# One exponential instruction per pair of heads, read from two neighbouring PSUM banks, in the last steps of an attention kernel

## The chip, the cores and the metric

The kernel runs on one core of a Trainium2 chip. The metric is the device time of one launch in microseconds (us); lower is better. Five engines work side by side and meet through semaphores: PE (TensorE, matmuls), ACT (ScalarE, the exponentials here), DVE (VectorE), POOL (GpSimd) and SP (DMA queues). Matmuls write into PSUM, which the kernel uses as eight banks of 128 partitions by 512 fp32 values.

## The reference

One transformer layer on x of shape (2, 1024, 256), fp32, with 16 heads of 16 features and a conditioning vector that shifts and scales both layer norms:

```
xn = layernorm(x) * (1 + scale_a) + shift_a
q, k, v = xn @ wq + bq, xn @ wk + bk, xn @ wv + bv        # 16 heads of 16
attn = softmax(q k^T / 4)                                  # over 1024 keys
x = x + (attn @ v) @ wo + bo
xn = layernorm(x) * (1 + scale_f) + shift_f
out = x + gelu(xn @ w1 + b1) @ w2 + b2                     # 1024 hidden features
```

## The kernel before

**Attention.** Heads are taken in 16 pairs, eight per batch element. For each pair there are eight *units*, which find the row maxima of 128 queries (matmul L750, `M`, read by DVE at L1030), and eight *steps*, which take 128 keys against all 1024 queries. A step has four score matmuls `E` of 512 queries each (L762), numbered j = 2 * half + head: j = 1, 0 are both heads of the first half of the queries, j = 3, 2 of the second, and they are issued in the order 1, 0, 3, 2 (`SCORE_ORDER`). ACT turns each into exponentials in SBUF (`exponentials`, L874). Two steps later four matmuls against the values (L778, `PV`) add the step to the sums `S` of the pair, which hold one bank through eight steps. ACT copies the sums out at the end (L912), PE transposes them (L688, `out`), and the quotient is taken on POOL or DVE.

**The order.** All engines run through the same loop over s from -13 to 127. Pass s issues the maxima of unit s + 13, the scores `E` of step s + 2 and the values `PV` of step s. From s = 115 on no maxima are left; the scores end with s = 125. In such a pass PE's order is E(j=1), E(j=0), PV, E(j=3), E(j=2), then side work. Side work in these passes: the transpose `turn` of the last maxima (s = 115), three early pieces `H` of the hidden layer of token group 0, six matmuls each (L742, s = 116, 118, 120), and `out` of pair 14 (s = 120). After the loop stands `tail_work`: the last `out`, the rest of the output projection, the second layer norm's transposes `N` (L717, read by ACT at L869), and the feed-forward layer (L742), with GELU on ACT (L882).

**The banks.** Which bank an item gets is worked out by `plan()` before any instruction is written. It walks through PE's order with rough clocks, keeps for each bank the time `free` at which it expects it to be read out, and gives each item the bank that is free first:

```
n = min((m for m in free if m in banks), key=lambda m: free[m])
clock["pe"] = max(clock["pe"], min(free[n], HELD))
bank[item], before[item] = n, last[n]
...
if item in early_hidden:
    free[bank[item]] += 50.0
```

The early `H` items keep their banks until ACT takes their GELU after the loop, so 50 us are added. On the chip, a matmul into a bank waits until the bank's last item, `before[item]`, has been read (`bank_free`): for an `E` that is the semaphore `act_done`, which ACT raises when the exponential has ended. PE takes its instructions in order, so what stands behind such a wait waits too.

**The waits of ACT.** An exponential waits for its scores (`act_psum`), and the first of each pass also for the values matmuls of three steps earlier (`pv_step`), since the exponentials rotate through three buffers.

Of the kernel before, what the change touches and what calls it, by code (L numbers as in the profile page):

```python
# [7 lines left out]
ACT = mybir.ActivationFunctionType  # L8
# [14 lines left out]
def layer_program(nc, x, cond, ln1_w, ln1_b, ln2_w, ln2_b, wq, bq, wk, bk, wv, bv, wo, bo,  # L23
# [16 lines left out]
    STEPS = PAIRS * TB  # L40
    LEAD = 13
    AHEAD = 2
    PROBS = AHEAD + 1
    FULLS = 4

    SCORE_ORDER = (1, 0, 3, 2)
    M_ORDER = (0, 1, 2, 3)
    TURN_AT = 4
    SCALE = float(HD) ** -0.5
# [5 lines left out]
    with ExitStack() as ctx:  # L55
# [3 lines left out]
        def sem(name):  # L59
            return ctx.enter_context(nc.semaphore(name))  # L60
# [42 lines left out]
        with ExitStack() as first_use:  # L103
            def sb1(name, shape, dt):
                return first_use.enter_context(nc.sbuf_tensor(name, shape, dt))
# [3 lines left out]
            probs = sb1("probs", [P, PROBS, 4, 512], F32)  # L109
# [23 lines left out]
        psum = ctx.enter_context(nc.psum_tensor("psum", [P, 8, 512], F32))  # L133
# [15 lines left out]
        act_psum, act_done = sem("act_psum"), sem("act_done")  # L149
# [76 lines left out]
        bank, before, place = {}, {}, {}  # L226
# [5 lines left out]
        def in_halves(s):  # L232


            return s % TB != 0 and not any(piece[0] in "QKOANV" for piece in side_work[s]) and s + LEAD < STEPS


        sums_after = {}
        for p in range(PAIRS - 1):
# [3 lines left out]
        def sequence(s):  # L243

            unit, step = s + LEAD, s + AHEAD
            maxima, scores = unit < STEPS, 0 <= step < STEPS
            line = []

            fill = []
            if s < 0:
                weighing = []
                if scores:
                    fill = [(2, 256), (4, 256)]
                elif not side_work[s] and s not in turned_in:
                    fill = [(4, 512)]
            elif s % TB == 0:
                weighing = [(2, slice(0, 512))]
            elif in_halves(s):  # L260
                weighing = [(2, slice(0, 256)), (4, slice(256, 512))]
            else:
                weighing = [(2, slice(0, 512))]
            for couple in range(4):
                line += [("PV", queries) for at, queries in weighing if at == couple]
                line += [("Z", n) for at, n in fill if at == couple]
                if couple == TURN_AT and s in turned_in:
                    line.append("turn")
                if maxima:
                    line.append(("M", M_ORDER[couple]))  # L270
                if scores:
                    line.append(("E", couple))
            line += [("PV", queries) for at, queries in weighing if at == 4]
            line += [("Z", n) for at, n in fill if at == 4]
            if TURN_AT == 4 and s in turned_in:
                line.append("turn")
            line.append("W")
            return line

        def reader(item):  # L280
            if item[0] == "H":
                return "hidden"

            return "vector" if item[0] in ON_VECTOR + ("M",) or item == ("out", PAIRS - 1, 0) else "scalar"

        def plan():

            free, last = {n: 0.0 for n in range(8)}, {n: None for n in range(8)}
            clock = {"pe": 0.0, "scalar": 0.0, "vector": 0.0, "hidden": 0.0}

            def visit(piece, cost, banks=range(8)):
                item, i = piece[:-1], piece[-1]
                if i == 0:
# [3 lines that stand above are left out]
                    free[n], last[n] = HELD, item  # L297
                clock["pe"] += cost
                if i == PIECES.get(item[0], 1) - 1:
                    who = reader(item)  # L300
                    if item[0] not in "MS":
                        place[item] = len(order[who]) + 1
                        order[who].append(item)
                    start = max(clock["pe"] + FILL, clock[who])
                    clock[who] = start + (0.0 if who == "hidden" else READ.get(item[0], 0.6))
                    free[bank[item]] = start + READ.get(item[0], 0.6) + BACK
                    if item in early_hidden:

                        free[bank[item]] += 50.0

            for n, piece in enumerate(head_work):

                visit(piece, 0.4, range(4) if n < DC else (0, 1, 2, 3, 5, 6))
            for s in range(-LEAD, STEPS):
                unit, step, seen = s + LEAD, s + AHEAD, 0
                banks = range(7) if s < 0 else range(8)
                for token in sequence(s):
                    if token[0] == "PV":
                        if s % TB == 0 and token[1].start == 0:

                            visit(("S", s // TB, 0), 0.0)
                            free[bank["S", s // TB]] = HELD
                        clock["pe"] += 0.1 + 0.9 * (token[1].stop - token[1].start) / 512.0
                    elif token[0] == "Z":
                        clock["pe"] += 0.2 + 0.9 * token[1] / 512.0
                    elif token == "turn":
                        visit(turned_in[s] + (0,), 0.4, banks)
                    elif token == "W":
                        for piece in side_work[s]:
                            visit(piece, 0.9 if piece[0] in "QKVO" else 0.5, banks)  # L330
                    else:
                        kind, couple = token
                        if kind == "M":
                            visit(("M", unit) + divmod(couple, 2) + (0,), 0.13, banks)
                        else:
                            visit(("E", step, SCORE_ORDER[couple], 0), 0.13, banks)
                            seen += 1
                    if s in sums_after and (seen == sums_after[s][1] or token == "W" and seen < sums_after[s][1]):
                        free[bank["S", sums_after[s][0]]] = clock["pe"] + 1.2
                        seen += 4  # L340
            free[bank["S", PAIRS - 1]] = clock["pe"] + 1.0
            for piece in tail_work:
                visit(piece, {"H": 1.4, "Y": 0.7}.get(piece[0], 0.6))

        plan()

        def finished(item):
# [15 lines left out]
        def closed_in(work, who):  # L363
            return [piece[:-1] for piece in work
                    if piece[-1] == PIECES[piece[0]] - 1 and reader(piece) == who]
# [461 lines left out]
        def _(act):  # L827
# [44 lines left out]
            def exponentials(step, j):  # L872
                act.wait_ge(act_psum, place["E", step, j])
                nc.scalar.activation(probs[:, step % PROBS, j, :], psum[:, bank["E", step, j], :], ACT.Exp,  # L874
                                     scale=SCALE).then_inc(act_done, 1)

            def gelu(tg, f):
                n = tg * FC + f
                act.wait_ge(hid_psum, n + 1)
                if n >= 4:  # L880
                    act.wait_ge(hid_ready, n - 3)
                nc.scalar.activation(hid_full[:, n % 4, :], psum[:, bank["H", tg, f], :], ACT.Gelu,  # L882
                                     bias=cols[:, B1 + f:B1 + f + 1]).then_inc(hid_full_ready, 1)
# [30 lines left out]
            for s in range(-LEAD, STEPS):  # L914
                step, done = s + AHEAD, 0
                if PROBS <= step < STEPS:

                    act.wait_ge(pv_step, step - PROBS + 1)
                for token in sequence(s):
                    if token == "turn":  # L920
                        if reader(turned_in[s]) == "scalar":
                            read_bank(turned_in[s])
                    elif token[0] == "E":
                        exponentials(step, SCORE_ORDER[token[1]])
                        done += 1
                        if s in sums_after and done == sums_after[s][1]:
                            take_sums(sums_after[s][0])
                if s in sums_after and done < sums_after[s][1]:
                    take_sums(sums_after[s][0])
                for item in closed_in(side_work[s], "scalar"):  # L930
                    read_bank(item)
# [221 lines left out]
```

## Time and profile before

| | |
|---|---|
| time, median of 3 runs | 514.45 us (514.21 to 514.7) |
| the profiled execution, its own time | 512.31 us |
| its span | 510.3 us |
| mean granted TensorE clock | 0.999 of full speed |
| busy: PE, DVE, ACT, POOL | 99%, 79%, 68%, 31% |

The busy time of an engine is its share of the span. PE's 99% does not say that PE works at its peak: matmuls overlap, and their ends are modelled. PEld is PE's loading of weights, which goes on beside matmuls; an idle stretch of PEld with a releaser is where a matmul's wait shows.

### The profile page before, as it was taken

The page shows a single profiled execution, that of the slowest core. Times are in us where ns is not written, and L with a number is a line of the kernel's source. Part 1 is how long each engine was busy: PE and PEld are TensorE (multiplying, and loading weights), DVE is VectorE, ACT ScalarE, POOL GpSimd, SP SyncE. Part 2 cuts the span into 40 slices and gives each one's busy share as a digit, 9 for nine tenths or more (in the row PEclk, how much of TensorE's full clock was granted, in tenths as well). Part 3 has the DMA queues.
Part 4 walks back from the last instruction along what each step waited for, and adds up shares of the span by engine and source line. Part 5 has one row for each costly group of instructions (what it writes and reads, how often), then busy time and mean ns, then how long its engine had stood idle before and what let it go on. Part 6 is the DMA issues. An engine that isn't in the chain of part 4 may idle for free.

```text
span 510.3 us, 9583 instructions
## 1 busy us (share of the span) xinstructions
PE 504.0 (99%) x3712; PEld 253.8 (50%) x3712; DVE 401.6 (79%) x741; ACT 345.0 (68%) x631; POOL 157.8 (31%) x148
## 2 busy tenths in 40 slices
PE   8999999999999999999999999999999999999997
PEld 4665353333333333333334443333334379898987
DVE  7457789999999999999989899999980067566271
ACT  2443358888888889889886778999888851413040
POOL 3052900202013572020725808821120701830000
PEclk9999999999999999999999999999999999999999
DMA  8278000505225044052253505050000000101011
GB/s 276 66 109 129 22 1 2 62 3 63 33 33 63 11 56 62 3 63 32 34 90 140 62 2 63 3 64 0 2 2 2 0 1 2 41 1 42 0 43 41
DMA packets 12560, 21.99 MB, mean 43 GB/s; under 512 B 2274, under 2 KB 8964, under 8 KB 12036
## 3 DMA queue, kind: packets, MB, share of 16 engines
q1 hardware_dynamic: 11564, 20.14, 23.7%
q10 hardware_dynamic: 952, 1.25, 0.8%
q8 instruction: 29, 0.48, 0.4%
q14 instruction: 15, 0.12, 0.1%
HBM read 6.57 MB, written 2.10 MB: 17 GB/s over the span
## 4 chain that ended last, share of the span: by engine, by line
PE 98%; ACT 1%; issue 0%; DVE 0%; ACTq 0%
PE psum L778 26%; PE psum L750 23%; PE psum L742 18%; PE psum L762 11%; PE psum L664 6%; PE psum L709 3%; PE psum L675 3%; PE psum L615 2%; PE psum L688 2%; PE psum L698 1%; PE psum L653 1%; PE psum L717 1%; PE psum L630 1%; PE psum L682 1%; ACT probs L874 0%
## 5 line engine op out<-in xcount | busy, mean ns | idle before, releaser
L1030 DVE TENSOR_REDUCE neg_half<-psum 128x1 f32<-128x512 f32 x512 | 316.7, 681 | 21.9 <-PE psum L750 21.0
L874 ACT ACTIVATE probs<-psum 128x512 f32<-128x512 f32 x512 | 278.4, 598 | 45.5 <-PE psum L762 39.5
L762 PE MATMUL psum<-stack 49*128 49x512 f32 x512 | 185.4, 452 | 0.1
L750 PE MATMUL psum<-stack 48*128 48x512 f32 x512 | 179.9, 445 | 0.0
L778 PE MATMUL psum<-probs,v_sb 128*17 128x256 f32 (+1 forms) x1688 | 151.3, 430 | 0.2 <-ACT probs L874 0.2
L750 PEld LDWEIGHTS psum<-stack 48*128 48x128 f32 x512 | 73.3, 185 | 108.2 <-ACT probs L874 47.4
L762 PEld LDWEIGHTS psum<-stack 49*128 49x128 f32 x512 | 75.1, 184 | 15.1 <-ACT probs L874 10.1
L778 PEld LDWEIGHTS psum<-probs,v_sb 128*17 128x17 f32 x1688 | 28.0, 95 | 73.7 <-ACT probs L874 62.0
L544 POOL TENSOR_TENSOR rsum<-wq_sb,minus_one 128x16 f32<-128x16 f32 x8 | 23.3, 2911 | 117.8 <-ACT wq_sb L862 117.8
L882 ACT ACTIVATE hid_full<-psum,cols 128x512 f32<-128x512 f32 x32 | 21.7, 690 | 51.4 <-PE psum L742 51.4
L742 PE MATMUL psum<-w_high,stack 128*128 128x256 f32 x256 | 46.9, 283 | 0.0
L544 POOL TENSOR_TENSOR rsum<-wk_sb,minus_one 128x16 f32<-128x16 f32 x7 | 20.3, 2907 | 81.6 <-ACT wk_sb L862 81.6
L742 PE MATMUL psum<-xn_of,w_high 128*128 128x512 f32 x128 | 41.1, 402 | 0.0
L742 PEld LDWEIGHTS psum<-w_high,stack 128*128 128x128 f32 x256 | 40.3, 192 | 0.2
L742 PE MATMUL psum<-w_low,stack 128*128 128x256 f32 x128 | 36.2, 283 | 0.0
L1068 DVE TENSOR_TENSOR x_sb<-psum,x_sb 128x256 f32<-128x256 f32 x16 | 6.0, 425 | 29.9 <-PE psum L742 29.9
L742 PEld LDWEIGHTS psum<-xn_of,w_high 128*128 128x128 f32 x128 | 23.5, 188 | 5.4 <-issue 0.5
L1106 DVE TENSOR_TENSOR stack<-hid_full,stack 128x512 fp32r<-128x512 f32 x32 | 24.8, 775 | 1.1
L742 PE MATMUL psum<-xn_of,w_low 128*128 128x512 f32 x64 | 25.2, 394 | 0.0
L742 PEld LDWEIGHTS psum<-w_low,stack 128*128 128x128 f32 x128 | 24.6, 192 | 0.2
L1104 DVE CAST stack<-hid_full 128x512 fp32r<-128x512 f32 x32 | 15.7, 490 | 9.3 <-ACT hid_full L882 9.3
L1054 DVE RECIPROCAL rsum<-psum 128x16 f32<-128x16 f32 x1 | 0.3, 258 | 27.9 <-PE psum L688 27.9
(89 smaller groups left out, 399.4 us busy)
## 6 DMA issues: line engine op xcount, KB each, us to landing
stack<-parts SPq DMA_DIRECT2D x90, 128.0 KB, 4.4
w_sb<-in_L_cond_w SPq DMA_DIRECT2D x2, 1024.0 KB, 6.5
out_dram<-x_sb SPq DMA_DIRECT2D x8, 256.0 KB, 2.2
x_sb<-in_x SPq DMA_DIRECT2D x3, 512.0 KB, 7.2
stack<-parts SPq DMA_DIRECT2D x9, 64.0 KB, 2.5
x_sb<-in_x ACTq DMA_DIRECT2D x1, 512.0 KB, 3.7
attn<-in_L_cond_wt_attn ACTq DMA_DIRECT2D x1, 512.0 KB, 6.4
attn<-in_L_cond_wt_ffn SPq DMA_DIRECT2D x1, 512.0 KB, 8.3
```

What stands on the lines that cost most here:

```text
L544: nc.gpsimd.tensor_tensor(rs, sums_sb[p % 2][:, :, :, HD], minus_one[:, :, :], ALU.pow).then_inc(rsum_ready, 1)
L664: mm = nc.tensor.matmul(to, (wq_sb if kind == "Q" else wk_sb)[:, piece, feats], xn_t[:, piece, tokens], start=(piece == 0), stop=(piece == ...
L675: last = nc.tensor.matmul(to[:, piece * D:(piece + 1) * D], xn_t[:, k, token:token + P], wv_sb[:, k, :], start=(k == 0), stop=(k == DC - 1))
L742: mm = nc.tensor.matmul(to, w[a], act[b], start=first and i == 0, stop=last and i == 2)
L750: nc.tensor.matmul(psum[:, bank["M", unit, side, h], :], stack_side(p, h, KS, 0)[:, qc * P:(qc + 1) * P], stack_side(p, h, KS, 1)[:, side ...
L762: nc.tensor.matmul(psum[:, bank["E", step, j], :], stack_side(p, h, KS + 1, 1)[:, kc * P:(kc + 1) * P], queries[:, half, :, :], start=True ...
L778: last = nc.tensor.matmul(psum[32 * j:32 * j + VW, bank["S", p], queries], v_sb[:, b, kc, c * (H // DC) + head + j % 2, :], probs[:, step ...
L874: nc.scalar.activation(probs[:, step % PROBS, j, :], psum[:, bank["E", step, j], :], ACT.Exp, scale=SCALE).then_inc(act_done, 1)
L882: nc.scalar.activation(hid_full[:, n % 4, :], psum[:, bank["H", tg, f], :], ACT.Gelu, bias=cols[:, B1 + f:B1 + f + 1]).then_inc(hid_full_r ...
L1030: nc.vector.tensor_reduce(neg_half[:, p % 2, side, TB * h + qc:TB * h + qc + 1], psum[:, bank["M", unit, side, h], :], axis=AX_X, op=ALU.m ...
L1104: nc.vector.tensor_copy(hid_high[:, f, :], hid_full[:, n % 4, :]).then_inc(hid_high_ready, 1)
L1106: nc.vector.tensor_tensor(hid_low[:, f, :], hid_full[:, n % 4, :], hid_high[:, f, :], ALU.subtract).then_inc(hid_ready, 1)
```

## The change

In the passes from s = 115 on (`together(s)`), ACT takes the exponentials of j = 1 and j = 0 in one instruction of 1024 values per partition, and those of j = 3 and j = 2 in another (`both_exponentials`). The instruction reads two banks as one range, so both scores have to stand in neighbouring banks, the even j in the lower one (the first of the two read) and the odd j in the upper. The planner therefore picks a pair of neighbours: the n for which the later of `free[n]` and `free[n + 1]` is earliest. The semaphore `act_done` rises by two when the whole instruction ends. The planner's cost of an exponential stays 0.48.

```
+        def together(s):
+
+            return s + LEAD >= STEPS
...
                         else:
-                            visit(("E", step, SCORE_ORDER[couple], 0), 0.13, banks)
+                            if together(s) and couple % 2 == 0:
+
+                                n = min(range(7), key=lambda m: max(free[m], free[m + 1]))
+                                side_by_side = (n, n + 1)
+                            j = SCORE_ORDER[couple]
+                            visit(("E", step, j, 0), 0.13, (side_by_side[j % 2],) if together(s) else banks)
...
+            def both_exponentials(step, half):
+                act.wait_ge(act_psum, place["E", step, 2 * half])
+                first = bank["E", step, 2 * half]
+                nc.scalar.activation(probs[:, step % PROBS, 2 * half:2 * half + 2, :], psum[:, first:first + 2, :],
+                                     ACT.Exp, scale=SCALE).then_inc(act_done, 2)
...
-                        exponentials(step, SCORE_ORDER[token[1]])
+                        if not together(s):
+                            exponentials(step, SCORE_ORDER[token[1]])
+                        elif token[1] % 2:
+                            both_exponentials(step, token[1] // 2)
```

On ACT, from the last pass of pair 13 to the first GELUs, the program of before has this (probs are the exponentials, out_t the sums, wk_sb and wq_sb the place where the sums of a pair wait for their division):

```order
L862 COPY wk_sb<-psum 128x272
L874 ACTIVATE probs<-psum 128x512 x26
L912 COPY out_t<-psum 128x512
L874 ACTIVATE probs<-psum 128x512 x6
L862 COPY wq_sb<-psum 128x272
L874 ACTIVATE probs<-psum 128x512 x20
L912 COPY out_t<-psum 128x512
L882 ACT_TABLE_LOAD
```

The changed program has this in the same place:

```order
L871 COPY wk_sb<-psum 128x272
L883 ACTIVATE probs<-psum 128x512 x8
L889 ACTIVATE probs<-psum 128x1024 x9
L927 COPY out_t<-psum 128x512
L889 ACTIVATE probs<-psum 128x1024 x3
L871 COPY wq_sb<-psum 128x272
L889 ACTIVATE probs<-psum 128x1024 x10
L927 COPY out_t<-psum 128x512
L897 ACT_TABLE_LOAD
```

44 exponentials of 512 values (18, 6 and 20 of them) have become 22 of 1024; the copies stand between the same scores as before.

PE's order of matmuls does not change at all; its banks and the semaphores it waits for do. In the tail, the sixteen transposes `N` of token groups 2 and 3 stood like this:

```order
L717 MATMUL psum<-ident,xn_t 128x128 [waits xhat2_ready,hid_full_ready]
L717 MATMUL psum<-ident,xn_t 128x128 x3
L717 MATMUL psum<-ident,xn_t 128x128 [waits xhat2_ready,hid_full_ready]
L717 MATMUL psum<-ident,xn_t 128x128 x3
L717 MATMUL psum<-ident,xn_t 128x128 [waits xhat2_ready,act_done]
L717 MATMUL psum<-ident,xn_t 128x128 x3
L717 MATMUL psum<-ident,xn_t 128x128 [waits xhat2_ready,act_done]
L717 MATMUL psum<-ident,xn_t 128x128 x3
```

And now:

```order
L726 MATMUL psum<-ident,xn_t 128x128 [waits xhat2_ready,hid_full_ready]
L726 MATMUL psum<-ident,xn_t 128x128 x3
L726 MATMUL psum<-ident,xn_t 128x128 [waits xhat2_ready,hid_full_ready]
L726 MATMUL psum<-ident,xn_t 128x128 x3
L726 MATMUL psum<-ident,xn_t 128x128 [waits xhat2_ready,hid_full_ready]
L726 MATMUL psum<-ident,xn_t 128x128 x3
L726 MATMUL psum<-ident,xn_t 128x128 [waits xhat2_ready,act_done]
L726 MATMUL psum<-ident,xn_t 128x128 x3
```

The third group of four no longer waits for ACT's read of an earlier `N` (`act_done`), but for an early GELU (`hid_full_ready`).

## Rows read from the trace of the kernel before

**Rows 1.** The page: busy time of each engine, and the chain that ended last.

```profile
PE 504.0 (99%) x3712; PEld 253.8 (50%) x3712; DVE 401.6 (79%) x741; ACT 345.0 (68%) x631; POOL 157.8 (31%) x148
...
PE 98%; ACT 1%; issue 0%; DVE 0%; ACTq 0%
```

**Rows 2.** Busy time by stretch; columns: stretch, length, busy us of each engine (instructions), clock, DMA.

```profile
core 0: us, PE busy (x) PEld busy (x) DVE busy (x) ACT busy (x) POOL busy (x), PEclk, DMA share, GB/s
380.28:386.92 6.64, 6.64 (x43) 2.43 (x43) 0.62 (x3) 5.19 (x10) 0.00 (x0) 1.00 0.02 4
386.92:396.92 10.00, 9.93 (x56) 4.26 (x57) 0.00 (x0) 8.06 (x17) 0.83 (x1) 1.00 0.00 0
396.92:407.69 10.77, 10.58 (x69) 3.04 (x67) 0.00 (x0) 10.23 (x20) 8.21 (x10) 1.00 0.00 0
```

**Rows 3.** PE's timeline, last passes: start us, length us, engine, line, operation, count, idle before.

```profile
396.49 0.50 PE L762 MATMUL psum<-stack 49*128 49x512 f32 x2
396.92 1.05 PE L778 MATMUL psum<-probs,v_sb 128*17 128x512 f32 x8
397.90 0.81 PE L762 MATMUL psum<-stack 49*128 49x512 f32 x4
398.64 1.05 PE L778 MATMUL psum<-probs,v_sb 128*17 128x512 f32 x8
399.63 1.41 PE L762 MATMUL psum<-stack 49*128 49x512 f32 x4
...
407.69 1.05 PE L778 MATMUL psum<-probs,v_sb 128*17 128x512 f32 x8 [0.19 <-ACT probs L874]
409.54 0.30 PE L688 MATMUL psum<-ident,out_t 128*128 128x128 f32 x1 [0.80 <-ACT out_t L912]
```

**Rows 4.** ACT's timeline of the same passes.

```profile
397.08 1.09 ACT L874 ACTIVATE probs<-psum 128x512 f32<-128x512 f32 x2 [1.12 <-PE psum L762]
398.43 9.20 ACT L874 ACTIVATE probs<-psum 128x512 f32<-128x512 f32 x18 [0.27 <-PE psum L762]
408.81 0.59 ACT L912 COPY out_t<-psum 128x512 f32<-128x512 f32 x1 [1.17 <-PE psum L778]
```

**Rows 5.** One exponential of that run, and the weight load that waited for it.

```profile
399.40 0.60 ACT L874 ACTIVATE probs<-psum 128x512 f32<-128x512 f32 x1
...
400.06 0.18 PEld L762 LDWEIGHTS psum<-stack 49*128 49x128 f32 x1 [0.24 <-ACT probs L874]
```

**Rows 6.** ACT's groups by shape: count, busy us, mean ns of one, idle before.

```profile
L874 ACT ACTIVATE probs<-psum 128x512 f32<-128x512 f32 x512 | 278.4, 598 | 45.5 <-PE psum L762 39.5
L912 ACT COPY out_t<-psum 128x512 f32<-128x512 f32 x16 | 9.3, 581 | 1.2 <-PE psum L778 1.2
L862 ACT COPY wq_sb<-psum 128x272 f32<-128x272 f32 x8 | 3.1, 392 | 0.0
L903 ACT ACTIVATE std<-eps_col 128x1 f32<-128x1 f32 x1 | 0.2, 203 | 0.0
```

**Rows 7.** ACT's timeline, two passes earlier in the stretch without maxima.

```profile
385.95 1.08 ACT L874 ACTIVATE probs<-psum 128x512 f32<-128x512 f32 x2 [1.01 <-PE psum L762]
387.30 3.05 ACT L874 ACTIVATE probs<-psum 128x512 f32<-128x512 f32 x6 [0.27 <-PE psum L762]
```

**Rows 8.** Timeline of the tail's transposes N, their reads, and the next matmuls.

```profile
433.41 1.04 PE L717 MATMUL psum<-ident,xn_t 128*128 128x128 f32 x8
434.05 2.30 ACT L869 ACTIVATE full<-psum,mod_add,mod_mul 128x512 f32<-128x512 f32 x3 [8.38 <-PE psum L717]
434.88 0.42 PEld L717 LDWEIGHTS psum<-ident,xn_t 128*128 128x128 f32 x4 [0.67 <-ACT full L869]
434.88 1.32 PE L717 MATMUL psum<-ident,xn_t 128*128 128x128 f32 x8 [0.43 <-ACT full L869]
435.54 0.42 PEld L717 LDWEIGHTS psum<-ident,xn_t 128*128 128x128 f32 x4 [0.25 <-ACT full L869]
435.93 0.19 PEld L742 LDWEIGHTS psum<-w_high,stack 128*128 128x128 f32 x1
```

**Rows 9.** Waits from 409.54 to the end, in which PE or PEld waited.

```profile
PEld psum L688 <- issue: 1.7, 1, 1.7
PEld psum L717 <- ACT full L869: 0.9, 2, 0.7
PE psum L688 <- ACT out_t L912: 0.8, 1, 0.8
PE psum L717 <- ACT full L869: 0.4, 1, 0.4
```

**Rows 10.** Busy time by stretch at the end of the span; columns as in Rows 2.

```profile
504.00:508.00 4.00, 3.19 (x27) 2.99 (x25) 1.50 (x4) 0.00 (x0) 0.00 (x0) 1.00 0.03 10
508.00:511.00 3.00, 0.00 (x0) 0.00 (x0) 0.00 (x0) 0.00 (x0) 0.00 (x0) 0.68 0.48 161
```

## The prediction

> **What bounds the kernel now.** I read the page's busy shares and its chain first: PE is busy for 99% of the span and the chain that ended last is PE for 98% [rows 1]. So an edit on ACT counts only where it makes PE wait, or stop waiting. Then the stretches by time: the passes without maxima lie between 380.28 and 407.69 us. In the first part, with the three pieces H, ACT has gaps (8.06 of 10.00 us busy); in the last 10.77 us it has almost none (10.23 busy) [rows 2]. Then the timelines. A group of eight L778 records is the PV of one pass. The PV at 396.92 is that of s = 121, the last one, at 407.69, that of s = 127, so the scores at 396.49 are the first of step 123 and the rest up to 127 follow [rows 3]. ACT runs their 20 exponentials from 397.08 to 398.43 + 9.20 = 407.63 with one gap of 0.27 in the profile's row [rows 4]; the last PV starts 0.06 later, and then the chain goes over the copy of the sums and the transposes at 409.54 into the tail. ACT sets the pace there: 18 exponentials in 9.20 us, less the 0.60 of the last, are (9.20 - 0.60) / 17 = 0.51 us each, gaps behind short PE delays included. PE's scores and PV of step 123 to 127 run just ahead of it.
>
> **What the change gives ACT.** 44 exponentials become 22 of double length. No row shows one of 1024 values. From below: an exponential of 512 takes 598 ns and one of a single value 203 ns, so 512 values more cost (598 - 203) / 511 * 512 = 396 ns, and one of 1024 takes 0.99 us. The two copies give the same slope: (581 - 392) / 240 = 0.79 ns a value, hence 1.00 us. From above: two instructions in sequence, 0.60 + 0.49 = 1.09 us, which is the length of the rows with x2 [rows 4, 6]. I take 1.02, near the slopes, since they are measured on the same engine and nothing shows that the second bank costs anything. So a fused instruction is worth at most 0.10 and in my value 0.07 us, if it runs without a new wait.
>
> **What the change takes away: a bank.** I followed `plan()` through both programs. Before, in passes 121 to 125, the three early H hold banks 2, 1 and 0, the sums of pair 15 hold 7, and each of the four scores of a step has a bank to itself (j = 1, 0, 3, 2 in banks 3, 5, 6, 4). Score j of a step waits only for exponential j of the step before, and PE runs up to four scores ahead. After, the H hold 1, 2 and 4 and the sums hold 0. Banks 3, 5, 6, 7 are left, but 3 has no free neighbour. The only neighbours are 5, 6 and 6, 7, and both contain 6. So from step 123 on the scores j = 1, 0 stand in 6, 5 and j = 3, 2 in 7, 6. The second pair can't be complete before the first has been read, nor the next first pair before the second. PE and ACT, which overlapped, now take turns, ten times (five steps, two pairs each).
>
> One turn: the matmul into bank 6 follows the end of the exponential by 400.06 - (399.40 + 0.60) = 0.06, I take 0.05 as the times are rounded [rows 5]. From the matmul's start to ACT's start there are 397.08 - 396.49 = 0.59 for the first exponential of a pass and 398.43 - 397.90 = 0.53 for a later one, 0.56 in the mean [rows 3, 4]. The two matmuls of a pair stand in one row with 0.50 for both, so the second comes with the first. Then 1.02 for the exponential. Sum 1.63 us a turn. PV, 397.90 - 396.92 = 0.98 before the next score can start [rows 3], lies in the first turn's exponential of 1.02 and costs nothing.
>
> Ten turns less one release: 16.3 - 0.05 = 16.25 us from the first score of step 123 to the end of the last exponential. Before, it was 407.63 - 396.49 = 11.14 [rows 3, 4]. **Term 1: +5.1 us.** What comes after the last exponential (PV, copy, transposes) is the same.
>
> **Steps 117 to 122.** Here the plan finds disjoint pairs (5, 4 and 7, 6, repeated for steps 118 to 121), so two fused instructions can alternate. PE has the H pieces, ACT waited for scores by 1.01 and 0.27 [rows 7], and PE is what is late. A fused instruction starts with the second score, which came with the first, and ends 0.07 earlier than the second of two did. The first score's bank is free 0.42 later than before (1.02 against 0.60), but its next user comes after PV and the other pair. For step 122 the second score still waits for the copy of pair 14's sums in bank 3; the copy comes a little earlier. **Term 2: -0.05 us.**
>
> **The tail.** PE waits there only twice besides the known start: for ACT's read of the transposes N, 0.67 and 0.25 [rows 8, 9]. The shifted banks change that. Before, the third and the fourth N used the banks of the first and the second. Now the third uses the bank of an early H, free for long, and only the fourth waits for the first N's read. The third can follow at once, and the fourth starts where the third did, at 434.88 instead of 435.54 [rows 8]. PE finds no other wait up to the end [rows 9], so this stays. **Term 3: -0.65 us.**
>
> **Sum.** 5.1 - 0.05 - 0.65 = +4.4 us. The profiled execution would go from 512.31 to 516.7. It lies 2.1 us under the median of the three runs; the shift is the same for both, so 514.45 + 4.4 = 518.8 us.
>
> **Rivals.** A measurement of this kernel can tell a change of about 0.2%, 1.0 us.
>
> (a) *Forecast: the shared bank makes PE and ACT take turns.* 0.80, 518.8 us. Its own range: the exponential at 0.99 or 1.09 gives -0.3 or +0.7 over ten turns; the latency at 0.53 or 0.59 throughout gives 0.3 either way; term 3 might not appear, +0.65. That is 518.2 to 520.5.
>
> (b) *The turns don't end last, and the change gains.* It would need the round trip to hide behind something, or four banks in two separate pairs. Then ACT's pace decides: 10 * (0.60 + 0.49 - 1.02) = 0.7 faster, with term 3 gives 513.1. It decides from the point where scores of the next pair are ready when a fused exponential ends. For it: ACT is 10.23 of 10.77 us busy, so a cheaper ACT is felt. Against it: bank 6 is in both pairs, and nothing else in the row covers 0.61 us of handing over. 0.07. The Trainium skill (ScalarE: Activation LUTs, What ACT_TABLE_LOAD costs) supports this side: it gives an ACTIVATE with immediate scale and bias a fixed cost of 186 ns beside 0.833 ns a value, and says that instructions in sequence overlap by about 93 ns. By that page a fused one would take an estimated 1.04 us and save some 93 ns a pair, an estimate of 0.9 us over ten pairs; in turns, a fused one of 1.04 would make the shift 4.6 and not 4.4.
>
> (c) *TensorE's clock falls.* In the last passes PE would work about 5 * (0.98 + 0.43 + 0.43) = 9.2 of 16.3 us, with a stop in each turn. In every stretch here the granted clock was 1.00, also with PE busy 3.19 of 4.00 us; it was lower only in the last stretch, 0.68, after PE had stopped [rows 2, 10]. At the lower of its two levels, 1.2 instead of 2.4 GHz, a PV would take 1.96, past the exponential, and delay five second pairs by 0.9 each, and 512 columns would take 0.2 us more in ten turns: +6.6, with 4.4 gives 525. 0.05. The Trainium skill (TensorE: Matmul & The Clock Gate, A second HAM failure mode: psum-queue depth-cycling) describes such a case: a matmul kernel that cycled through PSUM banks stood idle so often between groups that its clock swung between both levels. The trace here shows no such swing.
>
> (d) *An exponential over two banks is dearer than two single ones.* Each 0.1 us above 1.09 adds 1.0; at 1.2 the result is 520.6. Nothing in the profile shows a price for it. 0.08.
>
> **Range and chances.** 517.4 to 521.0 holds (a) with its bounds and most of (d); (b) and (c) are left out. Faster by over 0.2%: 0.06; within: 0.03; slower: 0.91.
>
> **What the new profile would show.** Exponentials of 1024 values at 0.99 to 1.09 us. In the last ten, starts 1.6 us apart, with ACT idle about 0.6 before each, released by PE's scores, and PEld at the scores idle for ACT ten times. The PV of s = 121 at about 396.9 as before, the transposes of 409.54 at about 414.6, PE's waits at N down from two to one short one, and the clock at 1.00. The forecast is wrong if the fused instructions in the last passes start less than 1.2 us apart, or if they do so and the tail makes up for it.

## The result and the profile after

The changed kernel takes 522.25 us (median of 4 runs, 521.29 to 523.52) against 514.33 (median of 4). The ratio is given as 1.0173, with a 95% interval of 1.0145 to 1.0202, which is 8.9 us slower; the two medians lie 7.9 us apart. A fall of the clock just after the start, which some executions of these kernels have, makes them about 1.9 us longer (last section), so a median of few runs also depends on how many of them have it. The forecast was 4.4 us slower and 518.8 us; the time lies above its range, 517.4 to 521.0.

The page of the changed kernel (busy time in 40 slices, and the granted clock of the same slices) already shows a place that before had not:

```profile
span 520.7 us, 9572 instructions
...
PE   8999999999999999999999999999999799999997
PEld 4565453333333333333334433333333169898987
...
PEclk9999999999999999999999999999999599999999
...
L889 ACT ACTIVATE probs<-psum 128x1024 f32<-128x1024 f32 x22 | 22.1, 1026 | 14.0 <-PE psum L771 13.9
```

In the 32nd slice PE is busy for 7 tenths and the clock stands at 5 tenths. The last row is the new instruction: 1026 ns each, close to the 1.02 us that was taken, but 14 us of ACT's idle time now stand before 22 of them. A table by stretch (columns as in [rows 2]) tells where the clock went:

```profile
398.28:404.80 6.52, 4.44 (x25) 1.36 (x24) 0.00 (x0) 3.88 (x4) 6.44 (x7) 0.97 0.00 0
404.80:418.40 13.60, 10.91 (x44) 2.34 (x44) 0.00 (x0) 6.06 (x7) 2.21 (x4) 0.51 0.00 0
418.40:420.60 2.20, 1.41 (x12) 0.15 (x9) 0.00 (x0) 1.01 (x3) 0.00 (x0) 1.00 0.00 0
```

From 398.28, the first score of step 123, PE worked 4.44 of 6.52 us, where before it worked 10.58 of 10.77 [rows 2]. Then the clock was at half, 1.2 GHz, for 13.6 us. ACT's timeline of the last passes answers to [rows 4]:

```profile
398.92 1.03 ACT L889 ACTIVATE probs<-psum 128x1024 f32<-128x1024 f32 x1 [1.13 <-PE psum L771]
400.59 1.02 ACT L889 ACTIVATE probs<-psum 128x1024 f32<-128x1024 f32 x1 [0.64 <-PE psum L771]
402.32 1.02 ACT L889 ACTIVATE probs<-psum 128x1024 f32<-128x1024 f32 x1 [0.71 <-PE psum L771]
403.99 1.02 ACT L889 ACTIVATE probs<-psum 128x1024 f32<-128x1024 f32 x1 [0.65 <-PE psum L771]
406.01 1.02 ACT L889 ACTIVATE probs<-psum 128x1024 f32<-128x1024 f32 x1 [1.00 <-PE psum L771]
408.55 1.02 ACT L889 ACTIVATE probs<-psum 128x1024 f32<-128x1024 f32 x1 [1.51 <-PE psum L771]
410.57 1.03 ACT L889 ACTIVATE probs<-psum 128x1024 f32<-128x1024 f32 x1 [1.00 <-PE psum L771]
...
419.88 0.59 ACT L927 COPY out_t<-psum 128x512 f32<-128x512 f32 x1 [1.17 <-PE psum L787]
```

The instructions no longer follow each other: ACT waits for PE before every one. At full clock the starts are 1.67 and 1.73 us apart, at half clock 2.02 and 2.54. PE's side, answering to [rows 3]:

```profile
399.69 0.81 PE L771 MATMUL psum<-stack 49*128 49x512 f32 x2
401.67 0.51 PE L771 MATMUL psum<-stack 49*128 49x512 f32 x2 [1.17 <-ACT probs L889]
402.10 1.05 PE L787 MATMUL psum<-probs,v_sb 128*17 128x512 f32 x8
403.08 0.81 PE L771 MATMUL psum<-stack 49*128 49x512 f32 x2
405.07 0.79 PE L771 MATMUL psum<-stack 49*128 49x512 f32 x2 [1.17 <-ACT probs L889]
405.79 1.91 PE L787 MATMUL psum<-probs,v_sb 128*17 128x512 f32 x8
407.63 0.79 PE L771 MATMUL psum<-stack 49*128 49x512 f32 x2
409.63 0.80 PE L771 MATMUL psum<-stack 49*128 49x512 f32 x2 [1.21 <-ACT probs L889]
```

PE stands still for 1.17 us once a pass, released by ACT; before, its longest stop in these passes was the 0.19 at 407.69 [rows 3]. At half clock PV takes 1.91 instead of 1.05 us, longer than the exponential beside it, and the scores of the second pair come behind it.

For comparisons between kernels the span is cut at ACT's last three copies of sums (`out_t`, pairs 13, 14 and 15). Before they start at 372.95, 392.00 and 408.81, after at 374.57, 393.81 and 419.88. That gives stretch A (13 to 14), B (14 to 15, with most of the last passes) and C (15 to the end of the span): before 19.05, 16.81, 101.49; after 19.24, 26.07, 100.82. Sum of the differences: +0.19 + 9.26 - 0.67 = +8.8 us, close to the 8.9 of the ratio. What lies ahead of stretch A differs by 1.6 us between these two profiles, from the start-up, and in other runs too of kernels that are the same there (last section); it is left out.

### The profile page after: what moved, and what is told of

Read it like the earlier page. It is cut to its first block, busy times and chain, and to the rows that moved or that the text cites. A ratio compares the mean times of both kernels' runs of the same rounds, so it can differ in the third digit from the quotient of the medians.

```text
span 520.7 us, 9572 instructions
## 1 busy us (share of the span) xinstructions
PE 509.5 (98%) x3712; PEld 254.7 (49%) x3712; DVE 401.8 (77%) x741; ACT 344.7 (66%) x609; POOL 158.1 (30%) x148
## 3 DMA queue, kind: packets, MB, share of 16 engines
q10 hardware_dynamic: 952, 1.25, 0.8%
## 4 chain that ended last, share of the span: by engine, by line
PE 96%; DMA 1%; ACT 1%; SPq 1%; issue 0%; DVE 0%; ACTq 0%
PE psum L787 27%; PE psum L759 23%; PE psum L751 18%; PE psum L771 11%; PE psum L673 6%; PE psum L718 3%; PE psum L684 3%; PE psum L697 2%; PE psum L624 1%; DMA full<-in_L_cond_bv 1%; PE psum L662 1%; PE psum L707 1%; PE psum L726 1%; ACT probs L889 1%; PE psum L691 1%; SPq L451 1%
## 5 line engine op out<-in xcount | busy, mean ns | idle before, releaser
L883 ACT ACTIVATE probs<-psum 128x512 f32<-128x512 f32 x468 | 256.0, 598 | 41.0 <-PE psum L771 35.4
L771 PE MATMUL psum<-stack 49*128 49x512 f32 x512 | 187.5, 460 | 4.8 <-ACT probs L889 4.8
L787 PE MATMUL psum<-probs,v_sb 128*17 128x256 f32 (+1 forms) x1688 | 154.1, 437 | 0.0
L889 ACT ACTIVATE probs<-psum 128x1024 f32<-128x1024 f32 x22 | 22.1, 1026 | 14.0 <-PE psum L771 13.9
## 6 DMA issues: line engine op xcount, KB each, us to landing
x_sb<-in_x SPq DMA_DIRECT2D x3, 512.0 KB, 7.0
x_sb<-in_x ACTq DMA_DIRECT2D x1, 512.0 KB, 3.7
attn<-in_L_cond_wt_attn ACTq DMA_DIRECT2D x1, 512.0 KB, 6.3
attn<-in_L_cond_wt_ffn SPq DMA_DIRECT2D x1, 512.0 KB, 7.8
```

Source lines behind the costliest of these rows:

```text
L771: nc.tensor.matmul(psum[:, bank["E", step, j], :], stack_side(p, h, KS + 1, 1)[:, kc * P:(kc + 1) * P], queries[:, half, :, :], start=True ...
L787: last = nc.tensor.matmul(psum[32 * j:32 * j + VW, bank["S", p], queries], v_sb[:, b, kc, c * (H // DC) + head + j % 2, :], probs[:, step ...
L889: nc.scalar.activation(probs[:, step % PROBS, 2 * half:2 * half + 2, :], psum[:, first:first + 2, :], ACT.Exp, scale=SCALE).then_inc(act_d ...
```

## The experiments

Nine kernels, all of which compute the reference in full.

**The changed kernel with disjoint pairs.** The banks are set by hand; the third early H moves one pass later.

```
-            spread(STEPS - LEAD + 1 + 2 * f, 1, ...)
+            spread(STEPS - LEAD + 1 + 2 * f + f // 2, 1, ...)
...
+            own = {("H", 0, 0): (1,), ("H", 0, 1): (2,), ("H", 0, 2): (0,), ("S", 15): (3,), ("out", 14, 0): (0,)}
...
+                banks = own.get(item, banks)
...
-                                n = min(range(7), key=...)
+                                n = min(range(7), key=...) if s == 115 else 4 + couple
```

> The fused exponentials stay in all passes from 115 on, but the banks are set by hand so that from step 118 on the pairs are 5, 4 and 7, 6, without a shared bank (early H in 1, 2, 0, the sums of pair 15 in 3, out of pair 14 in 0; to make that possible the third early H moves from pass 120 to 121). Theory 1 (the shared bank makes PE and ACT take turns, and the idle PE then loses its clock): no turns, no fall; about 0.6 us gained by the shorter pairs and 0.4 by the moved H, so 0.5 to 1.5 us faster than before, about 513.3, with the clock at 1.00 over the last passes. Theory 2 (an instruction over two banks is dear in itself or disturbs PE's writes): still several us slower than before, up to 522.

Measured: 512.75 us (12 runs) against 513.88 (23 runs), ratio 0.9995 (0.9980 to 1.0010). The loss is gone. Of the gain that was expected, 0.5 to 1.5 us, the runs show nothing clear. Stretches A, B, C: 19.20, 16.28, 101.47, in sum 0.4 us shorter than before. ACT's timeline has its fused instructions in runs again, the clock is 1.00:

```profile
398.67 1.02 ACT L892 ACTIVATE probs<-psum 128x1024 f32<-128x1024 f32 x1 [1.02 <-PE psum L774]
400.06 3.77 ACT L892 ACTIVATE probs<-psum 128x1024 f32<-128x1024 f32 x4 [0.37 <-PE psum L774]
404.10 2.86 ACT L892 ACTIVATE probs<-psum 128x1024 f32<-128x1024 f32 x3 [0.26 <-PE psum L774]
```

Within a run they are (3.77 - 1.02) / 3 = 0.92 us apart. One instruction over two banks takes 1.02 us, less than two single ones in sequence (1.09), so rival (d) is out.

**The same banks with single exponentials**, the control.

```
-                        if not together(s):
-                            exponentials(step, SCORE_ORDER[token[1]])
-                        elif token[1] % 2:
-                            both_exponentials(step, token[1] // 2)
+                        exponentials(step, SCORE_ORDER[token[1]])
```

> The same banks and the same moved H as the kernel with two disjoint pairs, but ACT takes 44 single exponentials as before. Control for it: the difference of the two is the fused instruction alone. Theory 1: about 513.9, so 0.5 us slower than the one with fused instructions and 0.4 faster than before. Theory 2 (fused instructions dear): faster than the fused one by several us.

Measured: 512.52 us, ratio to before 0.9989 (0.9974 to 1.0004). A, B, C: 19.13, 16.39, 101.53. In A and B the fused version is 19.20 + 16.28 against 19.13 + 16.39, 0.04 us apart: the fused instruction as such is worth nothing here, not the expected 0.5. That part of the expectation missed. The 0.3 us under before came with the moved H and the banks.

**The changed kernel's banks with single exponentials.** The edit is the one above, on the changed kernel.

> The changed kernel's banks, with bank 6 in both pairs, but 44 single exponentials. Theory 1: bank 6 still makes the second pair wait for the first one's exponential in it, only that this is the first of two singles going one way and the second the other; about 3.1 us a pass against 3.3 with fused ones, +4.2 us by turns alone, -0.7 in the tail, and the clock most likely falls too, +3 to +4: 517.5 to 522. Theory 2 (the fused instruction is what costs): about as before, 514.

Measured: 522.43 us, ratio 1.0182 (1.0160 to 1.0204), the same as the changed kernel and 0.4 above the expected range. A, B, C: 19.12, 25.60, 100.84. Without a single fused instruction 8.2 of the 8.8 us are there, with the same fall of the clock:

```profile
396.60:404.80 8.20, 6.46 (x40) 2.64 (x36) 0.00 (x0) 5.88 (x13) 5.86 (x6) 1.00 0.00 0
404.80:418.40 13.60, 10.65 (x40) 2.32 (x44) 0.00 (x0) 6.53 (x14) 3.15 (x5) 0.52 0.00 0
```

It is the choice of banks that costs, not the instruction that asked for it.

**The changed kernel with a fill for PE.** One matmul more, whose result nobody reads, into the free bank 3 of passes 121 to 124.

```
                             score_exp(step, SCORE_ORDER[couple])
+                            if 121 <= s < 125 and couple == 3:
+                                nc.tensor.matmul(psum[:, 3, 0:512], out_t[:, 0:P], out_t[:, 0:512], start=True, stop=True)
```

> The changed kernel with one more matmul of 512 columns, whose result nobody reads, into the free bank 3 behind the last score of passes 121 to 124, where PE stands idle for over 1 us. Theory 1 with the clock as its second half: the clock stays at 1.00, the turns stay 1.65 us, and the time falls from 522.3 to about 518 (turns +5.1, tail -0.7 over before). Rival (the clock's fall costs nothing that matters, and the 8 us are all due to waits): no faster than 522, or slower by the fill.

Measured: 517.8 us, ratio 1.0094 (1.0072 to 1.0117), so 4.8 us slower than before by the ratio. A, B, C: 19.20, 22.57, 100.83, in sum 5.3 us longer than before and 3.5 shorter than the changed kernel, by adding work. (The two ratios would make it 4.1, but they contain the start-up, which the stretches leave out.) The clock stayed at 1.00 and the turns remained:

```profile
396.60:404.80 8.20, 7.96 (x39) 2.28 (x38) 0.00 (x0) 4.78 (x5) 8.12 (x10) 1.00 0.00 0
404.80:418.40 13.60, 12.38 (x69) 5.21 (x66) 1.66 (x4) 8.99 (x11) 0.62 (x1) 1.00 0.00 0
```

```profile
399.01 1.02 ACT L891 ACTIVATE probs<-psum 128x1024 f32<-128x1024 f32 x1 [0.65 <-PE psum L771]
400.73 1.02 ACT L891 ACTIVATE probs<-psum 128x1024 f32<-128x1024 f32 x1 [0.70 <-PE psum L771]
402.40 1.02 ACT L891 ACTIVATE probs<-psum 128x1024 f32<-128x1024 f32 x1 [0.65 <-PE psum L771]
...
412.58 1.02 ACT L891 ACTIVATE probs<-psum 128x1024 f32<-128x1024 f32 x1 [0.65 <-PE psum L771]
```

The starts are 1.72 and 1.67 us apart in turn, as in the changed kernel before its clock fell, and a pass takes (412.58 - 399.01) / 4 = 3.39 us. This separates the two costs: turns alone lengthen B by 22.57 - 16.81 = 5.8 us, and the half clock by another 26.07 - 22.57 = 3.5.

**The kernel before, with free banks for the third and fourth N.**

```
+            own = {("N", 3, 0): (1,), ("N", 3, 1): (0,)}
...
+                banks = own.get(item, banks)
```

> The kernel before with one thing changed: the third and the fourth transposes N of the tail get the banks of the second and third early H, free for long, and no longer wait for ACT's reads. Theory: the waits of 0.67 and 0.25 us at these transposes vanish and nothing else changes, so 0.9 us from the transpose at 409.5 to the end, 99.8 instead of 100.8 us. Rival: the time comes back at a later wait in the tail (the splits on POOL or ACT's GELUs come last), and the stretch stays 100.8.

Measured: 511.56 us (11 runs) against 513.14 (34 runs), ratio 0.9974 (0.9957 to 0.9990). A and B are 19.04 and 16.80, as before; C is 100.55 instead of 101.49, 0.94 us shorter, as large as the two waits. PE has no wait of [rows 9] for L869 left, and none in their place.

**The changed kernel with two early H.** Its own planner, untouched; the third H opens the tail.

```
-        early_hidden = [("H", 0, f) for f in range(3)]
+        early_hidden = [("H", 0, f) for f in range(2)]
...
-        for f in range(3):
+        for f in range(2):
...
-        tail_work = (pieces(("out", PAIRS - 1, 0)) + hidden(0, 3) + ...
+        tail_work = (pieces(("out", PAIRS - 1, 0)) + hidden(0, 2, 3) + ...
```

> The changed kernel with its own planner untouched, but only two early H instead of three; the third is done first thing in the tail. Theory (the third early H in bank 4 leaves bank 3 without a free neighbour, and that alone makes the pairs share a bank): with bank 4 free the planner finds pairs 4, 3 and 7, 6 or 5, 4; no turns, no fall of the clock, ACT's fused exponentials under 1.1 us apart for most of the last ten; some 8 to 9 us faster than the changed kernel, 513 to 514, level with the kernel before or up to 1 us faster. Rival (the rule of the planner shares a bank anyway, or the move of H costs what the pairs give): 516 or more.

Measured: 512.1 us, ratio 0.9983 (0.9967 to 0.9998). A, B, C: 19.20, 15.37, 102.19, in sum 0.6 us shorter than before; B is shorter and C longer also because the third H has moved from one to the other. One held bank fewer, and the loss is gone with the planner's rule as it was:

```profile
399.04 3.84 ACT L889 ACTIVATE probs<-psum 128x1024 f32<-128x1024 f32 x4 [0.20 <-PE psum L771]
403.07 3.85 ACT L889 ACTIVATE probs<-psum 128x1024 f32<-128x1024 f32 x4 [0.19 <-PE psum L771]
407.11 1.02 ACT L889 ACTIVATE probs<-psum 128x1024 f32<-128x1024 f32 x1 [0.19 <-PE psum L771]
```

**The same with single exponentials.**

> The kernel with two early H and the planner's own pairs, but single exponentials: the control for the fused ones where ACT sets the pace and the pairs rotate over banks 3 to 7. Theory 1 (a fused instruction saves ACT its 0.07 us, and PE is far enough ahead): the stretch between the last two copies of the sums, 15.37 us with fused ones, is 0.4 to 0.6 longer. Theory 2 (what ACT saves is lost again, since a fused instruction frees its banks later and starts only with its second score): within 0.2 us of 15.37.

Measured: 512.0 us, ratio 0.9988 (0.9970 to 1.0005). A, B, C: 19.13, 15.27, 102.21: B is 0.10 us shorter than with fused ones. ACT runs the last 20 without a gap:

```profile
396.05 10.27 ACT L883 ACTIVATE probs<-psum 128x512 f32<-128x512 f32 x20
```

The fused ones need from 397.80 to 407.11 + 1.02 = 408.13, which is 10.33 us, for the same work. Without their three gaps, 0.58 us in sum, it would be 9.75, so ACT saves (10.27 - 9.75) / 10 = 0.05 us a pair, and the gaps take it back. So the second theory holds in its size, in both control pairs. Its reason, banks that come free later, is argued and not tried by itself; another part is shown further down: a fused instruction starts 0.06 us or more later after its scores than a single one.

**Disjoint pairs, with free banks for N**, fused and single: two kernels, the first two of this section with `("N", 3, 0): (2,), ("N", 3, 1): (0,)` added.

> The kernel with two disjoint pairs and fused exponentials, with the banks for the third and fourth N as well. Theory: the 0.4 us of its last passes and the 0.9 of the tail add up, 1.3 us faster than before, about 512.6. Rival: not faster than the kernel with two disjoint pairs alone (512.75).

> The same as the last, with single exponentials. Theory: within 0.2 us of it, since the first pair of these kernels differed by 0.09 us in these passes. Rival (fused exponentials are worth their 0.07 us each where the banks allow it): 0.5 us slower than with fused ones.

Measured: fused 512.75 us, ratio 0.9975 (0.9958 to 0.9992); single 511.35, ratio 0.9968 (0.9954 to 0.9983). A, B, C: fused 19.20, 16.28, 100.62, single 19.12, 16.40, 100.58; both sums are 1.25 us under before. By the stretches the gains of the moved H and of N add up, and fused or single makes no difference of 0.2 us. The medians say less, as they hold the start-up too: 512.75 is not under the 512.75 that the rival named (that one was measured beside 513.88 for before, this one beside 513.14), and the single kernel's median is 1.4 us lower, not within 0.2. These are the fastest kernels of the study by the stretches. By ratio, they and the kernel before with free banks for N can't be told apart, and each lies below before by its interval, by 0.25 to 0.32%.

## Why the prediction was wrong, step by step

- **ACT's price of a fused instruction**: 1.02 us taken, 1.026 measured. This step held.
- **The shared bank and the turns**: right in place and kind. The kernel with the same banks and single exponentials shows it without the fused instruction, the one with disjoint pairs shows its absence.
- **Term 1, the size of a turn**: 1.63 us taken, 1.67 and 1.72 measured with the fill (mean 1.70), so 5.8 us and not 5.1 in B. The exponential was right and so was the release (it ends at 400.59 + 1.02 = 401.61, the score starts at 401.67). The way from PE to ACT was not: 402.32 - 401.67 = 0.65 and, by ACT's idle of 0.65 less the release, 0.59 us for the other pair, where 0.59 and 0.53 were taken. Ten times 0.06 is 0.6 of the missing 0.7. The figures taken were those of single exponentials, and a fused one starts later after its scores. That the scores had to wait is not the reason. With single exponentials in the same banks, a score that stood still for its bank reaches ACT in 0.60 us, as one that had not did before (0.59), and a later one in 0.53:

```profile
402.32 0.50 PE L771 MATMUL psum<-stack 49*128 49x512 f32 x2 [1.17 <-ACT probs L883]
...
403.74 0.49 PE L771 MATMUL psum<-stack 49*128 49x512 f32 x2
```

```profile
402.92 1.08 ACT L883 ACTIVATE probs<-psum 128x512 f32<-128x512 f32 x2 [0.65 <-PE psum L771]
404.27 1.09 ACT L883 ACTIVATE probs<-psum 128x512 f32<-128x512 f32 x2 [0.26 <-PE psum L771]
```

  With fused exponentials in disjoint pairs, where these scores did not wait, it is 398.67 - 398.02 = 0.65 and 400.06 - 399.43 = 0.63 (ACT's rows stand with that kernel). Why a fused one starts later is open:

```profile
398.02 0.50 PE L774 MATMUL psum<-stack 49*128 49x512 f32 x2
...
399.43 0.81 PE L774 MATMUL psum<-stack 49*128 49x512 f32 x4
```

- **Term 2**: -0.05 taken, +0.19 measured in A. The banks account for +0.07 of it (single exponentials in these banks: 19.12), the fused instruction for the rest: all five profiles with it have 19.20 to 19.24 in A, the four with single exponentials and the same passes 19.12 or 19.13.
- **Term 3**: -0.65 taken, -0.67 measured in C. The trace after has one wait left at the transposes, 0.23 us, and the edit on the kernel before confirms the cause:

```profile
444.40 1.33 PEld L726 LDWEIGHTS psum<-ident,xn_t 128*128 128x128 f32 x12
445.97 0.42 PEld L726 LDWEIGHTS psum<-ident,xn_t 128*128 128x128 f32 x4 [0.23 <-ACT full L878]
446.36 0.19 PEld L751 LDWEIGHTS psum<-w_high,stack 128*128 128x128 f32 x1
```

- **The clock at 1.00: the step that failed.** The forecast put it among the rivals, (c), at 0.05, and left it out of the range. It fell to half for 13.6 us, in all four runs by their mean clocks (0.983 to 0.987), and cost 3.5 us in B. Without these 3.5 us the median would have been about 518.8, in the range, though that it meets the forecast so closely is chance, as the other terms of these stretches make 5.3 us and not 4.4. The turns were forecast in the right place; what they do to the clock was put at nothing in the sum. The forecast had the figures for it: PE would work 9.2 of 16.3 us. But it took comfort from a stretch that ended in PE's stop, 3.19 of 4.00 us busy at 1.00 [rows 10], in which PE was busy to the last matmul and only then idle. No row of before showed PE halting again and again, so nothing spoke for 1.00. The passage of the Trainium skill cited there (TensorE: Matmul & The Clock Gate, A second HAM failure mode: psum-queue depth-cycling) tells of a matmul kernel whose short, frequent stops between groups made its clock swing between the levels. The trace agrees with it in kind: clock 0.51 over 404.80 to 418.40, after a stretch with short stops and PE busy 4.44 of 6.52 us. It fell once and came back once in these passes, rather than swinging. The price given for the rival, 6.6 us or 1.3 a pass, was too high, mostly because three of the five passes ran at half clock and not all: a pass took 410.57 - 406.01 = 4.56 instead of 3.39 us, and three times 1.17 is 3.5.
- **Rival (b)**, a gain from ACT: not found in either control pair, even where no bank is shared. ACT saves 0.05 us a pair while it is behind, not the 0.07 taken, and loses it in waits for PE.

In sum: 5.8 (turns) + 0.2 (A) - 0.7 (tail) + 3.5 (clock) = 8.8 us, against 5.1 - 0.05 - 0.65 = 4.4 forecast.

## What to carry to other kernels

An edit that asks for neighbouring buffers takes away buffers that have no free neighbour: list who holds each bank in the stretch, and count the disjoint pairs, before counting what the wider instruction saves. Where two engines are found to take turns, price TensorE's clock with it; if a trace of before has no stretch with such halts, let the range reach to the half clock. Idle TensorE time that can't be avoided may be worth filling: four idle matmuls gave back 3.5 us here. And a latency read from one shape of instruction is an estimate for another: the fused exponential started 0.06 us later after its scores, ten times over.

## What the hardware showed that was not expected

- The clock fell in the midst of work. PE was never still for more than about 1.2 us in a row, in both kernels with the shared bank; with four fills in the same gaps it stayed at 1.00.
- A fused exponential starts later after its scores than a single one: 0.65 against 0.59 us for the first of a pass, 0.59 to 0.63 against 0.53 for the second. It makes no difference to the first of a pass whether the score itself had to wait for its bank (0.65 and 0.65 fused, 0.60 and 0.59 single).
- In some executions the clock is also low for a moment after the start, in four of the eleven profiles. The profile of the changed kernel has it, that of the kernel before has not (stretch of each, columns as in [rows 2]):

```profile
10.00:20.00 10.00, 9.33 (x34) 5.34 (x34) 4.53 (x21) 3.27 (x6) 0.00 (x0) 0.83 0.45 149
```

```profile
10.00:20.00 10.00, 10.00 (x46) 6.66 (x46) 5.69 (x23) 4.46 (x8) 0.00 (x0) 1.00 0.42 143
```

  It comes with 1.6 us more up to stretch A (374.57 against 372.95). The runs of one kernel spread over 2 to 3 us with it: of the 34 executions of the kernel before in one session, 17 have a mean clock of 0.999 or 1.000 and a median of 512.31 us, the other 17 have 0.997 and 514.14. Among the executions without the fall, the three kernels with free banks for N have medians of 511.11 to 511.32, some 1.0 to 1.2 us under these 512.31, as by their stretches. What decides which way the start-up goes is open.
